# Graph attention layer 1: new order of maxima, weights and norms, and the inverse root by logarithm and a Newton step

## The diff under test

On VectorE the maxima of the next block move between the divisions of parts 1 and 2, the second half of the join goes between parts 0 and 1, and the row statistics go behind the bias. On TensorE the weights are turned ahead of the logits. On ScalarE the exponential moves ahead of the tail, and the norm's rows go to just before the copy of the logits; a logarithm and an exponential of 128x8 values are added. On GpSimd the norm's scalars are made in two pieces, before and after the source gathers, with a Newton step instead of the power.

```diff
-                def norm(r):
+                def variances(r):
                     pool.wait_ge(stats, r + 1)
+                    s, w = st[r % 2], wk
+                    c.do(nc.gpsimd.tensor_tensor(w[:, 0, :], s[:, :, 1], s[:, :, 4], ALU.subtract))
+                    c.do(nc.gpsimd.tensor_tensor(w[:, 1, :], s[:, :, 2], s[:, :, 5], ALU.add))
+                    c.then(nc.gpsimd.tensor_tensor(w[:, 2, :], s[:, :, 1], s[:, :, 4], ALU.add))
+                    c.do(nc.gpsimd.tensor_tensor(w[:, 3, :], w[:, 0, :], half[:, :], ALU.mult))
+                    c.then(nc.gpsimd.tensor_scalar(w[:, 4, :], w[:, 1, :], 1.0 / F, LN_EPS, ALU.mult, ALU.add))
+                    c.then(nc.gpsimd.tensor_tensor(w[:, 3, :], w[:, 3, :], w[:, 3, :], ALU.mult))
+                    nc.gpsimd.tensor_tensor(w[:, 4, :], w[:, 4, :], w[:, 3, :], ALU.add).then_inc(vars_ready, 1)
+                    c.do(nc.gpsimd.tensor_scalar(w[:, 5, :], w[:, 2, :], -0.5, None, ALU.mult))
+
+                def newton(r):
+                    w, t = wk, rs[r % 2]
+                    pool.wait_ge(vars_ready, r + 1)
+                    pool.wait_ge(roots, r + 1)
                     if r >= 2:
                         pool.wait_ge(normed, r - 1)
-                    norm_chain(nc, c, st[r % 2], wk, half, 2 * U, rs[r % 2], scalars)
+                    c.then(nc.gpsimd.tensor_tensor(w[:, 0, :], root[:, 1, :], root[:, 1, :], ALU.mult))
+                    c.then(nc.gpsimd.tensor_tensor(w[:, 0, :], w[:, 0, :], w[:, 4, :], ALU.mult))
+                    c.then(nc.gpsimd.tensor_scalar(w[:, 0, :], w[:, 0, :], -0.5, 1.5, ALU.mult, ALU.add))
+                    c.then(nc.gpsimd.tensor_tensor(t[:, 0, :], w[:, 0, :], root[:, 1, :], ALU.mult))
+                    nc.gpsimd.tensor_tensor(t[:, 1, :], w[:, 5, :], t[:, 0, :], ALU.mult).then_inc(scalars, 1)
                     pool.wait_ge(scalars, r + 1)
...
                     if 0 <= r - 2:
-                        norm(r - 2)
+                        variances(r - 2)
                     if r + 4 < G:
-                        gathers(r + 4)
+                        gathers_s(r + 4)
+                    if 0 <= r - 2:
+                        newton(r - 2)
+                    if r + 4 < G:
+                        gathers_d(r + 4)
...
             @block.tensor
+                    if 0 <= r + 1 < G:
+                        core.pe_probs(pe, r + 1)
                     if 0 <= r + 2 < G:
                         core.pe_logits(pe, r + 2)
-                    if 0 <= r + 1 < G:
-                        core.pe_probs(pe, r + 1)
...
             @block.scalar
                     if 0 <= r - 2 < G:
-                        norm_rows(r - 2)
+                        act.wait_ge(vars_ready, r - 1)
+                        nc.scalar.activation(root[:, 0, :], wk[:, 4, :], ACT.Ln).then_inc(logs, 1)
+                        act.wait_ge(logs, r - 1)
+                        nc.scalar.activation(root[:, 1, :], root[:, 0, :], ACT.Exp, scale=-0.5).then_inc(roots, 1)
                     if 0 <= r + 1 < G:
                         core.act_same(act, r + 1)
+                        core.act_exp(act, r + 1)
                     if 0 <= r < G:
                         core.act_tail(act, r)
                         exp_y(r)
-                    if 0 <= r + 1 < G:
-                        core.act_exp(act, r + 1)
+                    if 0 <= r - 2 < G:
+                        norm_rows(r - 2)
                     if 0 <= r + 2 < G:
                         core.act_logits(act, r + 2)
...
                 def join(r):
-                    v.wait_ge(exps_y, r + 1)
+                    v.wait_ge(biased, r + 1)
...
+                def join_exps(r):
+                    v.wait_ge(exps_y, r + 1)
+                    c.wait()
+                    t = kept[r % NK]
...
                     if 0 <= r < G:
                         core.v_weighted(v, r, 0, y[r % 2])
+                    if 0 <= r - 1:
+                        join_exps(r - 1)
+                    if 0 <= r < G:
                         core.v_weighted(v, r, 1, y[r % 2])
-                    if 0 <= r - 1:
-                        rows_stats(r - 1)
+                    if r + 1 < G:
+                        core.v_maxima(v, r + 1)
                     if 0 <= r < G:
                         core.v_weighted(v, r, 2, y[r % 2])
                         core.v_weighted(v, r, 3, y[r % 2])
                         v.wait_ge(core.sums_read, 4 * r + 4)
                         nc.vector.tensor_tensor(y[r % 2][:, :, :], y[r % 2][:, :, :], row_of(m["bias_b"][:, :], U), ALU.add
                                                 ).then_inc(biased, 1)
-                    if r + 1 < G:
-                        core.v_maxima(v, r + 1)
+                    if 0 <= r - 1:
+                        rows_stats(r - 1)
                     if r + 1 < G:
                         add_own(r + 1)
```

More of the change, by code:

```diff
@@ L914, in gat1_phase @@
         wk, half = sb("wk", [P, 6, 2 * U]), sb("half", [P, 2 * U])
+        root = sb("root", [P, 2, 2 * U])
         queue = m["gather_sems"].all
@@ L917, in gat1_phase @@
         own_out, kept_out = [sem(f"own_out{i}") for i in range(NO)], [sem(f"kept_out{i}") for i in range(NK)]
-        own_added, biased, exps_y, sums_y, stats, scalars, normed, vec, pool_n = (
-            sem(n) for n in ("own_added", "biased", "exps_y", "sums_y", "stats", "scalars", "normed", "vec", "pool_n"))
+        own_added, biased, exps_y, sums_y, stats, vars_ready, logs, roots, scalars, normed, vec, pool_n = (
+            sem(n) for n in ("own_added", "biased", "exps_y", "sums_y", "stats", "vars_ready", "logs", "roots", "scalars", "normed",
+                             "vec", "pool_n"))
         with nc.Block() as block:
@@ L926, in _, with gathers_s @@
                 c.then(nc.gpsimd.memset(half[:, :], -0.5))
-                def gathers(r):
+                def gathers_s(r):
                     if r >= NS:
@@ L936, in gathers, with gathers_d @@
                             bounds_check=bound, oob_is_err=False).then_inc(got_s[r % NS], 16)
+                def gathers_d(r):
                     if r >= NE:
@@ L951, in norm @@
                     pool.wait_ge(scalars, r + 1)
                 for r in range(4):
-                    gathers(r)
+                    gathers_s(r)
+                    gathers_d(r)
                 for r in range(G + 2):
                     if 0 <= r - 2:
-                        norm(r - 2)
+                        variances(r - 2)
                     if r + 4 < G:
-                        gathers(r + 4)
+                        gathers_s(r + 4)
+                    if 0 <= r - 2:
+                        newton(r - 2)
@@ L1054, in join @@
                     t = kept[r % NK]
-                    c.then(nc.vector.scalar_tensor_tensor(out=t[:, :, :], in0=y[r % 2][:, :, :], scalar=0.0,
+                    c.do(nc.vector.scalar_tensor_tensor(out=t[:, :, :], in0=y[r % 2][:, :, :], scalar=0.0,
                                                           in1=raw_d[r % NE][:, :, :], op0=ALU.max, op1=ALU.add))
+                def join_exps(r):
+                    v.wait_ge(exps_y, r + 1)
+                    c.wait()
+                    t = kept[r % NK]
                     nc.vector.scalar_tensor_tensor(out=t[:, :, :], in0=ey[r % 2][:, :, :], scalar=1.0, in1=t[:, :, :],
```

## The program it belongs to

```python
def gat(h):                                   # 8 heads of 32
    feat = (h @ W_fc).reshape(N, H, D)
    el, er = (feat * attn_l).sum(-1), (feat * attn_r).sum(-1)
    e = leaky_relu(el[src] + er[dst], 0.2)
    ee = exp(e - segment_max(e, dst)[dst])
    alpha = ee / segment_sum(ee, dst)[dst]
    rst = segment_sum(feat[src] * alpha[:, :, None], dst) + bias
    return elu(rst).reshape(N, HD)            # the softmax over one path is 1
x = layernorm(x + gat(x))
```

## The kernel as it stood

| what | before |
|---|---|
| median of 3 runs | 4619.88 us (4615.81 to 4628.22) |
| profiled execution, its span | 4622.39 us, 4620.6 us |
| mean granted TensorE clock | 0.87 |
| busy: TensorE matmul, VectorE, ScalarE, GpSimd | 77%, 76%, 46%, 70% of the span |
| 1200 to 1500 us: TensorE, VectorE, ScalarE, GpSimd busy | 258.70, 250.41, 191.50, 246.74 of 300 us |

### Profiler output for the unedited kernel

How to read it: one execution, slowest core, us unless ns; L and a number is a source line. 1 busy time by engine, 2 the same in 40 slices (tenths; PEclk the granted TensorE clock), 3 DMA queues, 4 the chain that set the end, 5 groups by cost and what they waited for, 6 DMA issues and landing times. The chain is left out here.

```text
span 4620.6 us, 54098 instructions
## 1 busy us (share of the span) xinstructions
PE 3555.2 (77%) x15602; PEld 2482.4 (54%) x15602; DVE 3491.3 (76%) x9201; ACT 2142.7 (46%) x4280; POOL 3234.3 (70%) x3604
## 2 busy tenths in 40 slices
PE   4888999996888888857777737777777777558875
PEld 3656777774565555535454425454554545346553
DVE  6999999995888888862212128999999999769885
ACT  1222333333666666642222226777777777622222
POOL 2444677756888888838888866777777777367776
PEclk9899999998989999979988867777777777779998
DMA  4555676553444444435555533333333333145553
GB/s 136 217 207 208 220 238 237 227 212 129 151 149 155 152 152 151 150 108 105 103 102 102 100 72 91 107 105 104 109 100 113 99 109 107 64 145 180 166 160 120
DMA packets 335987, 653.76 MB, mean 141 GB/s; under 512 B 61242, under 2 KB 241255, under 8 KB 323148
## 3 DMA queue, kind: packets, MB, share of 16 engines
q1 hardware_dynamic: 211084, 429.70, 27.4%
q0 software_dynamic: 122304, 220.50, 19.2%
q10 hardware_dynamic: 2304, 0.11, 0.0%
HBM read 351.95 MB, written 309.21 MB: 143 GB/s over the span
## 5 line engine op out<-in xcount | busy, mean ns | idle before, releaser
L879 PE MATMUL ps_sum<-msg,same 128*128 128x264 f32 x1960 | 575.2, 449 | 101.4 <-DVE y_g L899 55.1
L879 PEld LDWEIGHTS ps_sum<-msg,same 128*128 128x128 f32 x1960 | 419.6, 224 | 245.4 <-DVE y_g L899 102.3
L1228 DVE COPY adds_add<-ps_add_add 128x1024 f32<-128x1024 f32 x49 | 60.0, 1225 | 507.2 <-PE ps_add_add L1255 492.1
L433 PEld LDWEIGHTS ps_dots_d<-vec_cols,turns_d 128*128 128x128 f32 x3136 | 377.2, 192 | 114.1 <-issue 59.8
L456 PE MATMUL ps_rank_d<-pick,coefT_d 128*128 128x512 f32 x784 | 422.7, 625 | 1.8 <-DVE x_d L472 1.1
L424 ACT ACTIVATE turns_d<-ps_turn_d 128x512 f32<-128x512 f32 x392 | 231.0, 595 | 405.1 <-PE ps_turn_d L414 398.9
L1245 PE MATMUL ps_sum_add<-equal_add,mrow_add 128*128 128x256 f32 (+3 forms) x784 | 282.6, 524 | 161.0 <-ACT mrow_add L1179 161.0
L570 POOL DMA_INDIRECT node_slot<-slot_s,one_idx x196 | 193.5, 987 | 286.3 <-DMA node_slot<-slot_s,one_idx 145.1
L433 PE MATMUL ps_dots_d<-vec_cols,turns_d 128*128 128x64 f32 x3136 | 379.1, 274 | 8.6 <-ACT turns_d L424 8.1
L808 PE MATMUL ps_probs<-ident,probs 8*128 8x8 f32 x784 | 141.8, 304 | 289.5 <-ACT probs L801 289.5
L1144 POOL DMA_INDIRECT mid_rows<-adds_add,aidx_add x196 | 310.0, 1582 | 72.0 <-issue 58.9
(11 more groups left out here) (257 smaller groups left out, 9642.5 us busy)
## 6 DMA issues: line engine op xcount, KB each, us to landing
x_d<-x_dram SPq DMA_DIRECT2D x49, 2048.0 KB
out_dram<-x_d SPq DMA_DIRECT2D x49, 2048.0 KB
ends<-dst_rows_dram SPq DMA_DIRECT2D x98, 256.0 KB, 4.7
run_rows<-kept_g SPq DMA_DIRECT2D x49, 512.0 KB, 3.1
mid_rows<-kept_g SPq DMA_DIRECT2D x49, 512.0 KB, 4.5
mid_rows<-own_g SPq DMA_DIRECT2D x49, 512.0 KB, 5.9
end_rows<-lifted_g SPq DMA_DIRECT2D x49, 512.0 KB, 3.5
end_rows<-y_g SPq DMA_DIRECT2D x49, 512.0 KB
```

The lines of the kernel that those rows point to most:

```text
L433: t = self.nc.tensor.matmul(self.ps_dots[k % 2][:, 3 * j:3 * j + DOTS], self.turns[q % 2][:, c, u * P:(u + 1) * P], self.m["vec_cols"][:, ...
L879: t = self.nc.tensor.matmul(self.ps_sum[j % 2][:, 0:H * HW], self.same[r % 2][:, tri(u, j):tri(u, j + 1)], self.msg[:, u, :, :].rearrange( ...
```

## Expected

GpSimd was taken to bound the layer: dropping the power against four more short instructions saves about 0.5 us a block priced alone, nothing by window mean; 0.15 us taken, 49 x 0.15 = 7 us, so 4612 us, range 4575 to 4648 us.

## On the chip

The kernel now needs 1.4% less time.

The changed kernel takes 4554.03 us (median, 4542.82 to 4561.74) against 4621.73 us before on the same chip: ratio 0.9857, 95% interval 0.9838 to 0.9875. That is 67.7 us, or 1.4 us for each of the 49 blocks, nearly ten times the 7 us that the prediction's sum gave.

A forecast was written before the change was run, and what follows sets the result against it.

The forecast's parts named there:

- the prediction's sum: Whole kernel: 0.15 us saved in each of 49 blocks, 7 us in all, giving 4612 us.
- The side: Whole kernel: faster by over 0.3% with chance 0.40, within 0.3% 0.33, slower 0.27.
- GpSimd sets the pace: In this layer: GpSimd is full and sets the block at 18.8 to 19 us; almost no idle time has another engine behind it.
- each short GpSimd instruction was priced at its mean in the kernel before, 0.44 us: GpSimd's norm chain: short instructions average about 0.44 us in the window, held up beside VectorE; alone about 0.28 us.
- 1.9 us saved by dropping the power: GpSimd's norm chain: the power goes, saving 1.92 us a block.
- 1.8 us spent on four more short instructions: GpSimd's norm chain: thirteen short instructions replace nine, costing 1.8 us by the window mean, or 1.1 us alone.
- the 0.15 us a block of the forecast: GpSimd's block: saving taken between about 0.5 us (instructions priced alone) and nothing (priced by the window mean).
- the 0.3 us for changing a second time between arithmetic and gathers: GpSimd's block: perhaps 0.3 us more for changing between arithmetic and gathers a second time.
- bringing the maxima forward is slack as long as GpSimd is full: VectorE: earlier maxima would cut its 2.5 us a block wait for turned weights, but gain nothing while GpSimd is full.
- The feared loop: VectorE, ScalarE, TensorE: late norms delay copies, turns, sums; 18.3 us, block 19.6 us, kernel about 4650 us; slower: chance 0.27.

## Afterwards

### Why the prediction was wrong

The forecast was 4612 us, in a range from 4575 to 4648 us; the kernel takes 4554.03 us against 4621.73 us. The side was right, the size was not.

**The main cause of the gain.** GpSimd sets the pace of this layer before and after the change, and the change made its block shorter: busy 15.75 us before, 14.48 us after, with 3.4 us idle in both, which is the whole step of the block from 19.11 to 17.85 us. Nearly all of it, 1.2 us, lies in the chain of short instructions that makes the norm's scalars: ten took 5.9 us, thirteen take 4.7 us. At their shortest durations the ten, with the power, cost 3.5 us and the thirteen, with the Newton step, 2.6 us; the rest is time in which GpSimd is held up beside VectorE, 2.4 us before and 2.1 us after. So in the changed kernel 0.9 us of the 1.2 us comes from the cheaper chain and 0.3 us from less hold-up.

The new order has its part in that, and the two parts do not simply add up. With the new order and the old power the kernel took 0.9917 of the time before, though GpSimd executed the same instructions as before: its ten chain instructions fell from 5.9 to 5.0 us a block, all of it hold-up. With the new scalars and the norm's rows late on ScalarE, but the old order on VectorE and TensorE, the hold-up grew to 3.9 us and the kernel took 1.0128 of the time before. Both together gave 0.9857. TensorE's granted clock in the stretch, a mean between its two levels, was 0.91 of full speed before and 0.97 after; it was not needed for such a gain, since with one of VectorE's two joins left out of the kernel before the block fell to 18.14 us at 0.91.

**GpSimd sets the pace: right, and now shown.** The prediction read it from GpSimd's gaps, behind which no other engine stood. With nothing changed but the power turned into a multiplication, the kernel before took 4567.86 us against 4630.77 us. With the Newton step's first four short instructions made one in the changed kernel, it took 0.9785 of the time before in place of 0.9857.

**What failed: each short GpSimd instruction was priced at its mean in the kernel before, 0.44 us, wherever it would stand.** From this came 1.9 us saved by dropping the power, 1.8 us spent on four more short instructions, and the 0.15 us a block of the forecast. Measured, the nine short instructions took 3.97 us and the thirteen take 4.71 us: four more cost 0.74 us and not 1.8 us. Nor did the 0.3 us for changing a second time between arithmetic and gathers show, as GpSimd's idle time went from 3.36 to 3.38 us. An instruction's shortest time is 0.20 us; what lies above it is time in which it is held up beside a VectorE instruction such as one of the two joins, which add the ELU's parts to the residual rows (128x1024 values, 1.21 us), or the bias add (1.23 us). In the kernel before, the chain stood beside both joins in every block of the stretch, and its 5.9 us held 2.4 us of such meetings. That is a matter of phase, and not a property of the instruction. In the changed kernel thirteen chain instructions cost 4.7 us, 0.36 us each. The Trainium skill ("SBUF — State Buffer", section "SBUF: two separate sides") describes an exclusive lock on a port pair that VectorE and GpSimd share, taken among others by a VectorE instruction with two SBUF inputs against a GpSimd instruction that reads SBUF. The traces agree: a GpSimd sum of 0.20 us lasted 1.62 us beside the first join, and with the second join left out of the kernel before, its time fell by 39 us, though VectorE, which lost 1.2 us of work, had been waiting 2.5 us a block. And in 600 us of the kernel before, GpSimd's instructions, gathers included, took 138 us above their shortest durations, 133 us of it in those whose longest overlap was with a VectorE instruction that reads two SBUF tiles; beside VectorE's products with values in PSUM they lasted 5 to 35 ns longer on average.

**The step "bringing the maxima forward is slack as long as GpSimd is full" failed for the same reason.** The prediction put the new order at nothing, since VectorE only waits for GpSimd. But VectorE's order decides which GpSimd instructions it holds up: the new order with the old power gave 38 of the 66 us by the ratios (0.83% of 4621.73 us), and by the profiled blocks 1.09 of 1.26 us.

**The feared loop exists, but not in this kernel.** The prediction's other side was a loop: sums and bias on VectorE, then ScalarE's exponential, the norm's rows that the change moves later there, the copies behind them, TensorE's turns and the next sums, with a block of 19.6 us. In the changed kernel it does not set the pace: VectorE waits only 43.6 us in 600 for sums, and GpSimd waits for no other engine. The sum of that loop was too long as well. With the Newton step shortened on GpSimd the loop does close, and one turn took 16.9 us: 9.1 us on VectorE where the prediction took 9.9 us, 7.8 us behind it where it took 8.4 us, and none of the 1.3 us that it added for latency and meetings. With the new scalars and the late rows of the norm, but the old order on VectorE and TensorE, a longer loop binds, through the maxima at the end of VectorE's block: 4684.76 us, 1.28% slower than before. So by the trace the early maxima are what makes these late rows possible; that moving the maxima alone would do is not shown.

**What stays open.** How much the new scalars add to the new order: the ratios with and without them differ by 0.6%, 28 us; the profiled blocks of 18.02 and 17.85 us by 49 x 0.17 = 8 us. The time ahead of the layer, which the change does not touch, differs by up to 19 us between the profiled executions, so the runs do not settle it. Which of the moves sets the phase was tried for the joins only, and it is not they: side by side again in the changed kernel they left the ratio at 0.9874.

### What to carry to other kernels

Where GpSimd is full, look at its instructions' shortest and mean durations: the difference is time lost to VectorE, and it depends on which instructions stand side by side, so a reordering of VectorE can pay although VectorE has slack. Price an instruction at its shortest time plus the meetings of its new place, not at its old mean. And before moving a slow stage later (the norms here), follow what stands behind it in that engine's fixed order, since that move, made with the new scalars but with the old order around it, lost 1.3%.

### What the runs showed of the hardware that was not expected

GpSimd's power of 128x8 values took 1.674 us at its shortest, where a product or a sum of the same shape took 0.20 us: about eight such instructions. An indirect gather's instruction on GpSimd also meets VectorE: 1.80 us beside a join in place of 0.99 us. And a block need not be steady: GpSimd's blocks in the kernel before lasted from 17.7 to 20.5 us in the same stretch, as the first join fell from 0.5 to 2.5 us after the chain's start, while with the power out each lasted 17.3 us and the join fell 2.4 us after the start each time.
